# A spiral scan: one row for each term of a sum, split ahead of the turn

## The diff under test

Each of the four possible terms of a group's window (only odd distances carry a coefficient) and the own ring's term keeps a column, and so a row, of its own; nothing is reduced, and the product with `v_sel`, whose rows repeat for each term, does the summing. VectorE splits the terms into a rounded high part, written twice, and a low part before TensorE turns them. ScalarE's copy of 124 rows (96 before) releases the next product. `finish(c - 1)` comes after `neighbours(c)`, and outside the stages with three and four live groups TensorE's `hand_over` comes after `add_sums`. With one group live there are 7 idle products ahead of the turn instead of 8. The two coefficient tables become one, and the setup of `v_rows`, `sel` and `s_rows` follows the new rows.

```diff
-WIN = 7
+WIN = 4
+TERMS = (V_ROWS + 1) * WIN
+OWN_AT, IN_AT, BIAS_AT = 0, 64, 124
...
                 for part, level in HIGH_ROWS_AT.get(c, ()):
-                    n = S_COUNT[part, level]
-                    act.wait_ge(s_turned, n)
-                    act.activation(s_rows[0:96, part, :], psum[0:96, BANKS + part, 0:P], ACT.Copy).then_inc(hi_row, 1)
+                    act.wait_ge(s_turned, S_COUNT[part, level])
+                    act.activation(s_rows[0:BIAS_AT, part, :], psum[0:BIAS_AT, BANKS + part, 0:P],
+                                   ACT.Copy).then_inc(s_ready, 1)
...
             def neighbours(part, level, c):
...
                 dve.wait_ge(y_ready, c + 1)
-                dve.tensor_tensor(win[part][:, 0:n + 1, :], hist[:, g0:g1 + 1, level + 1:level + 1 + WIN],
-                                  coef_in_sb[:, at_in:at_in + (n + 1) * WIN].rearrange("p (g w) -> p g w", w=WIN),
-                                  ALU.mult).then_inc(win_ready, 1)
-                dve.tensor_tensor(blocks(own[part], 0, n),
-                                  thrice(hist[:, g0:g1, PAD + level:PAD + level + 1].rearrange("p g o -> p (g o)"), n),
-                                  thrice(coef_own_sb[:, at_own:at_own + n], n), ALU.mult).then_inc(own_ready, 1)
-                own_ops += 1
-                dve.wait_ge(win_ready, S_COUNT[part, level])
-                dve.tensor_reduce(blocks(inner[part], 0, n + 1),
-                                  win[part][:, 0:n + 1, :].rearrange("p (o g) w -> p o g w", o=1).broadcast_to(
-                                      [P, 3, n + 1, WIN]), axis=AX.X, op=ALU.add).then_inc(in_ready, 1)
-                in_ops += 1
+                dve.tensor_tensor(by_kind[:, :, 0:n].rearrange("p k (g w) -> p k g w", w=WIN),
+                                  hist[:, g0:g1 + 1, level + 1:level + 8:2].rearrange(
+                                      "p (o g) w -> p o g w", o=1).broadcast_to([P, 2, g1 - g0 + 1, WIN]),
+                                  coef_sb[:, at:at + 2 * n].rearrange("p (k g w) -> p k g w", k=2, w=WIN),
+                                  ALU.mult).then_inc(terms_ready, 1)
+                term_ops += 1
...
+                dve.wait_ge(terms_ready, term_ops)
+                rows = columns[part].rearrange("p (k n) -> p k n", n=IN_AT)[:, 0:3:2, 0:3 * TERMS].rearrange(
+                    "p k (r n) -> p k r n", r=3)
+                dve.tensor_copy(rows[:, :, 0:2, 0:n].bitcast(f32r),
+                                by_kind[:, :, 0:n].rearrange("p k (o n) -> p k o n", o=1).broadcast_to(
+                                    [P, 2, 2, n])).then_inc(split_ready, 1)
+                done = 2 * S_COUNT[part, level]
+                dve.wait_ge(split_ready, done - 1)
+                dve.tensor_tensor(rows[:, :, 2, 0:n].bitcast(f32r), by_kind[:, :, 0:n], rows[:, :, 0, 0:n],
+                                  ALU.subtract).then_inc(split_ready, 1)
-            def sum_rows(part, level):
-                turned = psum[:, BANKS + part, 0:P]
-                n = S_COUNT[part, level]
-                dve.wait_ge(hi_row, n)
-                dve.tensor_tensor(s_rows[64:96, part, :], turned[64:96, :],
-                                  s_rows[64:96, part, :].bitcast(f32), ALU.subtract).then_inc(s_ready, 1)
 
             for c in range(TILES):
                 dot(c)
+                for part, level in NEIGHBOURS_AT.get(c, ()):
+                    neighbours(part, level, c)
                 if c:
                     finish(c - 1)
-                for part, level in SUM_ROWS_AT.get(c, ()):
-                    sum_rows(part, level)
-                for part, level in NEIGHBOURS_AT.get(c, ()):
-                    neighbours(part, level, c)
-                for part, level in SUM_ROWS_NOW.get(c, ()):
-                    sum_rows(part, level)
...
             def turn(part, level):
-                a, b = own[part], inner[part]
-                t = psum[0:96, BANKS + part, 0:P]
-                own_n, in_n = SUMS_DONE[part, level]
-                pe.wait_ge(own_ready, own_n)
-                pe.wait_ge(in_ready, in_n)
-
-                pe.matmul(t, a, ident[:, :], start=True, stop=False)
-                pe.matmul(t, b[:, 0:3 * B], shift_sb[:, 0, :], start=False, stop=False)
-                pe.matmul(t, b[:, 1:3 * B + 1], shift_sb[:, 1, :], start=False, stop=True).then_inc(s_turned, 1)
+                col = columns[part]
+                t = psum[0:BIAS_AT, BANKS + part, 0:P]
+                pe.wait_ge(split_ready, 2 * S_COUNT[part, level])
+                pe.matmul(t, col[:, 0:BIAS_AT], ident[:, :], start=True, stop=False)
+                pe.matmul(t, col[:, IN_AT:IN_AT + BIAS_AT], shift_sb[:, 0, :], start=False, stop=False)
+                pe.matmul(t, col[:, IN_AT + WIN:IN_AT + WIN + BIAS_AT], shift_sb[:, 1, :], start=False,
+                          stop=True).then_inc(s_turned, 1)
...
             for c in range(TILES):
-                if c + AHEAD < TILES:
+                n = live(SEQ[c][0])
+
+                if n in (3, 4) and c + AHEAD < TILES:
                     hand_over(c + AHEAD)
                 add_sums(c)
-                alone = live(SEQ[c][0]) == 1
-                if alone:
-                    idle_products(8)
+                if n not in (3, 4) and c + AHEAD < TILES:
+                    hand_over(c + AHEAD)
+                if n == 1:
+                    idle_products(7)
                 for part, level in TURN_AT.get(c, ()):
                     turn(part, level)
-                    if alone:
+                    if n == 1:
                         idle_products(2)
```

More of the change, by code:

```diff
@@ L107, in coef_layout @@
 def coef_layout():
-    at_in, at_own, o_in, o_own = {}, {}, 0, 0
+    at, o = {}, 0
     for level in range(LEVELS - 1):
@@ L113, in coef_layout @@
             if g1 > g0:
[L114 to L120, removed]
+                at[part, level] = o
+                o += 2 * (g1 - g0 + 1) * WIN
+    return at, o
+COEF_AT, N_COEF = coef_layout()
 def wrap_of(level):
@@ L155, in shape_tables @@
     assert len(np.unique(wave_row)) == wave_row.size
-    coef_in = np.zeros((P, N_IN), np.float32)
-    coef_own = np.zeros((P, N_OWN), np.float32)
+    coef = np.zeros((P, N_COEF), np.float32)
     wrap = np.zeros((P, 2, LEVELS // 8), np.float32)
@@ L177, in shape_tables @@
                 d = t - i2
+                at = COEF_AT[part, level] + (g2 - g0) * WIN + (7 - d) // 2
                 if r2 == r:
                     assert d == 1
-                    coef_own[rows, AT_OWN[part, level] + g - g0] = 1.0 / len(near)
+                    coef[rows, at] = 1.0 / len(near)
                 else:
-                    assert r2 == r - 1 and 1 <= d <= WIN and g2 - g == (q == 0)
-                    coef_in[rows, AT_IN[part, level] + (g2 - g0) * WIN + WIN - d] = 1.0 / len(near)
+                    assert r2 == r - 1 and d in (1, 3, 5, 7) and g2 - g == (q == 0)
+                    coef[rows, at + (groups_of(part, t)[1] - g0 + 1) * WIN] = 1.0 / len(near)
     part_i = np.arange(P)
-    sel = np.zeros((P, V_ROWS + 2), np.float32)
+    sel = np.zeros((P, V_ROWS + 5), np.float32)
+    j = part_i % IN_AT
+    term = (j < 3 * TERMS) & (part_i < BIAS_AT)
+    bias_hi, bias_lo = part_i == BIAS_AT, part_i == BIAS_AT + 1
     for i in range(V_ROWS):
-        sel[:, i] = ((part_i < 3 * B) & (part_i % B == i)) | (part_i == 3 * B) | (part_i == 3 * B + 1)
-    sel[:, V_ROWS] = part_i == 3 * B
-    sel[:, V_ROWS + 1] = part_i == 3 * B + 1
+        sel[:, i] = (term & (j % TERMS // WIN == i)) | bias_hi | bias_lo
+    sel[:, V_ROWS:] = np.stack([term & (j // TERMS != 1), term & (j // TERMS == 1), bias_hi, bias_lo,
+                                bias_hi | bias_lo], 1)
     shift = np.zeros((P, 2, P), np.float32)
@@ L193, in shape_tables @@
     shift[part_i[P - B:], 1, part_i[P - B:] - (P - B)] = 1.0
-    return store_row, wave_row, coef_in, coef_own, wrap, sel, shift
-TABLES = ("store_row", "wave_row", "coef_in", "coef_own", "wrap", "sel", "shift")
+    return store_row, wave_row, coef, wrap, sel, shift
+TABLES = ("store_row", "wave_row", "coef", "wrap", "sel", "shift")
 def pair_ops(k):
@@ L230, in build @@
 def build(nc, x, dwk, dwb, pwk, pwb, gamma, beta, mmean, mvar, w1, b1, w2, b2, wy,
-          store_row, wave_row, coef_in, coef_own, wrap, sel, shift, s_pre, s_x, out):
+          store_row, wave_row, coef, wrap, sel, shift, s_pre, s_x, out):
     f32, f32r = mybir.dt.float32, mybir.dt.float32r
@@ L261, in build @@
         v_rows = sb("v_rows", [P, HID])
-        sel_sb = sb("sel_sb", [P, V_ROWS + 2])
+        sel_sb = sb("sel_sb", [P, V_ROWS + 5])
         b2_col = sb("b2_col", [P, 1])
@@ L279, in build @@
         in_relu = Region(relu_rows[:, :, :, :].rearrange("p a b c -> p (a b c)"), R_SLOTS * CK * RROW)
-        coef_in_sb = in_relu.take(N_IN)
-        coef_own_sb = in_relu.take(N_OWN)
+        coef_sb = in_relu.take(N_COEF)
```

(102 more changed lines are left out.)

## The computation

```python
h = relu(x)                                          # (32, 56, 56, 256)
h = depthwise_conv(h, dw_kernel, dilation=2) + dw_bias
h = pointwise_conv(h, pw_kernel) + pw_bias
x = h * inv + (beta - moving_mean * inv)

g = x.reshape(B, h * w, c)
def step(g, inp):
    ci, ni, nm, nc = inp
    local = g[:, ci, :]
    nb = g[:, ni, :]
    neigh = (nb * nm[None, :, None]).sum(axis=1) / nc
    u = jnp.concatenate([local, neigh], axis=-1)
    y_sc = jnp.tanh(u @ w1 + b1) @ w2 + b2
    g = g.at[:, ci, :].set(local + y_sc[:, None] * w_y[None, :])
    return (g, None)
g, _ = jax.lax.scan(step, g, (pidx, nidx, nmask, ncnt))
```

## Where the time went without the edit

| quantity | value |
|---|---|
| time, median of three runs | 4911.14 us |
| the profiled execution's own time | 4917.09 us |
| its span | 4915.3 us |
| TensorE matmul busy | 4548.0 us, 93% |
| VectorE busy | 4007.8 us, 82% |
| ScalarE busy | 2524.1 us, 51% |
| GpSimd busy | 3448.7 us, 70% |
| granted TensorE clock, mean | 0.991 |

### Its profile

The page is one execution under the profiler, slowest core; times in us unless marked ns, Lnnn a source line. Parts: engine busy times, 40 slices in busy tenths (PEclk is TensorE's granted clock), DMA queues, the critical chain, the costliest instruction groups (busy, mean ns, idle before and its releaser), DMA issues.

```text
span 4915.3 us, 62803 instructions
## 1 busy us (share of the span) xinstructions
PE 4548.0 (93%) x19641; PEld 3325.6 (68%) x19641; DVE 4007.8 (82%) x6101; ACT 2524.1 (51%) x4459; POOL 3448.7 (70%) x2480
## 2 busy tenths in 40 slices
PE   4999999999999999999999999988888888887888
PEld 3788878888788887888888878744444444444445
DVE  7888888888886888888888888288888888877753
ACT  4566656666656565666666655433444444333321
POOL 2888888888887888888888888566666655554332
PEclk8999999999999999999999999999999999999999
DMA  4444444444444444444444442499999988876531
GB/s 100 128 137 133 136 131 139 131 136 130 141 130 138 129 136 133 133 138 133 138 131 136 132 138 106 174 310 297 291 314 294 287 272 259 248 228 194 174 126 36
DMA packets 395142, 835.36 MB, mean 170 GB/s; under 512 B 76864, under 2 KB 178496, under 8 KB 394688
## 3 DMA queue, kind: packets, MB, share of 16 engines
q1 hardware_dynamic: 249152, 417.31, 30.9%
q0 software_dynamic: 143408, 411.26, 22.4%
q10 hardware_dynamic: 2256, 2.77, 0.2%
HBM read 419.95 MB, written 425.85 MB: 172 GB/s over the span
## 4 chain that ended last, share of the span: by engine, by line
PE 69%; ACT 9%; DVE 9%; issue 8%; DMA 4%; POOL 1%; SPq 0%; DVEq 0%; POOLq 0%; ACTq 0%
PE psum L887 12%; PE psum L889 12%; PE psum L888 12%; PE psum L871 12%; PE psum L900 9%; DVE psum L733 4%; ACT relu_rows L548 4%; PE psum L860 3%; PE psum L909 3%; DMA out<-dw_rows 2%; PE psum L919 2%; ACT psum L566 1%; PE psum L921 1%; ACT u_hi L571 1%; PE psum L920 1%
## 5 line engine op out<-in xcount | busy, mean ns | idle before, releaser
L658 DVE SCALAR_TENSOR_TENSOR dw_rows<-relu_rows,taps,dw_rows 128x1792 f32<-128x1792 f32 x872 | 1804.2, 2080 | 6.2 <-ACT relu_rows L548 5.2
L448 POOL DMA_INDIRECT s_pre<-eo,wave_idx x784 | 1333.2, 1701 | 251.2 <-issue 220.0
L442 POOL DMA_INDIRECT s_x<-xo,wave_idx x784 | 1217.8, 1553 | 374.9 <-issue 227.2
L461 POOL DMA_INDIRECT out<-dw_rows x897 | 893.8, 996 | 836.6 <-DVE dw_rows L741 602.0
L887 PE MATMUL psum<-w_hi,u_hi 128*128 128x512 f32 x3136 | 1384.1, 441 | 0.0
L889 PE MATMUL psum<-w_hi,u_lo 128*128 128x512 f32 x3136 | 1232.2, 393 | 0.0
L888 PE MATMUL psum<-w_lo,u_hi 128*128 128x512 f32 x3136 | 1225.7, 391 | 0.0
L900 PE MATMUL psum<-dw_rows,ident 128*128 128x512 f32 x1794 | 958.9, 617 | 164.5 <-DVE near L733 158.2
L502 ACT ACTIVATE eo<-psum 128x512 f32<-128x512 f32 x784 | 468.3, 597 | 1226.5 <-PE psum L889 1156.8
L566 ACT ACTIVATE psum<-psum 128x512 f32<-128x512 f32 x897 | 522.1, 582 | 906.4 <-PE psum L909 906.4
L871 PE MATMUL psum<-pw,dw_rows 128*128 128x256 f32 x3136 | 818.8, 384 | 67.1 <-ACT psum L557 55.6
(11 more groups left out here) (92 smaller groups left out, 4011.2 us busy)
## 6 DMA issues: line engine op xcount, KB each, us to landing
dw_rows<-s_pre SPq DMA_DIRECT2D x615, 256.0 KB
x_tok<-x SPq DMA_DIRECT2D x112, 896.0 KB, 6.8
dw_rows<-s_x SPq DMA_DIRECT2D x615, 128.0 KB
dw_rows<-s_pre SPq DMA_DIRECT2D x169, 192.0 KB
dw_rows<-s_x SPq DMA_DIRECT2D x169, 96.0 KB
out<-dw_rows POOLq DMA_INDIRECT x897
s_x<-xo,wave_idx POOLq DMA_INDIRECT x784, 3.2
s_pre<-eo,wave_idx POOLq DMA_INDIRECT x784, 3.5
```

The costliest lines, as they stand in the source:

```text
L442: pool.indirect_dma_start(s_x, bass.IndirectOffsetOnAxis(wave_idx[:, n:n + 1], 0), xo[:, n % XO_SLOTS, :], None, bounds_check=TILES * P - ...
L448: pool.indirect_dma_start(s_pre, bass.IndirectOffsetOnAxis(wave_idx[:, n:n + 1], 0), eo[:, n % EO_SLOTS, :], None, bounds_check=TILES * P - 1,
L461: pool.indirect_dma_start(out_rows, bass.IndirectOffsetOnAxis(store_idx[:, c:c + 1], 0), o_t[:, c % OUT_SLOTS, :], None, bounds_check=OUT_ ...
L658: dve.scalar_tensor_tensor(out=dst, in0=pair_rows(relu_rows, k + ky - 1, c, 2 * kx * NB), scalar=taps[:, c, 3 * ky + kx:3 * ky + kx + 1], ...
```

## Forecast, written ahead of the run

VectorE and the handshakes around it were taken to set the scan's pace, not arithmetic. Savings of 30 + 38 + 28 + 22 = 118 us gave 4,793 us, with a range of 4,745 to 4,855 us.

## Measured

Run time went down by 2.8%.

The kernel after takes 4770.91 us (median of four runs, 4768.68 to 4772.91); the kernel before, beside it on the same chip, took 4908.68 us. The ratio is 0.9718, 95% interval 0.9702 to 0.9735: about 138 us less.

A forecast was written before the change was run, and what follows sets the result against it.

The forecast's parts named there:

- equally costly trio: Scan, VectorE: a product, a rounding copy and a subtraction in strict sequence, about 0.7 us, near the old four operations.
- Seven to five groups live: First three stages of the scan, some 965 us: the DMA leaves little to win, only 30 us saved.
- Four and three groups: Scan stages with four and three chains: dropping the wait gives about 0.17 us a tile, 224 tiles, 38 us.
- Two groups: Scan stage with two chains: a tile falls from 2.63 to 2.2 us, 28 us over 64 tiles.
- One group: Scan stage with one chain: a level of 4.80 us loses net 0.7 us, 32 levels, 22 us.
- The slower side: Scan, VectorE: three dependent operations cost 0.4 us more for each of 414 sets, about 4,930 us; chance of slower 0.05.

## Looking back

### Why the prediction was right, and which of its terms were mis-sized

**The main cause.** The change takes VectorE out of the way between ScalarE's copy of the turned rows and TensorE's product with the sums. Before, VectorE subtracted there, once for each of 414 sets (a set is the sums of one half of the groups for the next level). With an operation of the same form put back between the two (it waits for the copy and releases the product) the kernel took 1.0096 times the kernel before, against 0.9718 for the change as made, and the scan 1766 us against 1586; the kernel before has 1719. Of these 180 us the operation's own work is 45 (the scan takes 1631 us with an operation that waits for no other engine and releases nothing), VectorE standing still for the copy 24 more (1655 us when it waits but releases nothing; only the 16 with four groups live are clear of the scatter of a stage), and the product's waiting for a place late in VectorE's program the other 111. This is the price of the added operation and not the make-up of the gain: the added operation stands behind the next sums, where the subtraction stood ahead of them with two and more groups live, so its path is longer. The new orders of the same change are the smaller part: with all of them undone the scan still took 1598 us. With one group live, though, they are all of it: undone, that stage takes 156 us, as before.

How the gain is made up is read from the traces of before and after. With four and three groups live it is VectorE that stood still. Before, it was idle 40.7 and 18.2 us in these stages ahead of the subtraction, until the copy was there. The windows of the two stages, before and then after (us, then busy time of TensorE, its weight loads, VectorE, ScalarE and GpSimd):

```profile
4150.00:4384.00 234.00, 202.54 (x767) 107.41 (x767) 189.56 (x650) 91.73 (x192) 125.37 (x129) 1.00 0.80 244
4384.00:4584.00 200.00, 159.98 (x674) 91.34 (x673) 154.52 (x555) 73.34 (x160) 93.53 (x97) 1.00 0.66 201
...
4111.00:4311.00 200.00, 192.27 (x768) 114.20 (x767) 184.85 (x585) 91.65 (x191) 133.37 (x129) 1.00 0.90 284
4311.00:4484.00 173.00, 158.30 (x673) 95.87 (x672) 150.86 (x489) 73.60 (x160) 93.50 (x97) 1.00 0.75 230
```

VectorE's work fell by 8 us (344 to 336), its idle time by 53 (90 to 37). With two groups live VectorE did not wait for the copy; there TensorE's product waited for VectorE, as the chain that ended last shows (before; L741 is the finishing step, L797 the subtraction, L909 the product):

```profile
4636.74 0.34 DVE dw_rows L741
4637.08 0.03 issue
4637.11 0.30 DVE u_hi L797
4637.41 0.04 issue
4637.45 0.52 PE psum L909
```

**The direction and the mechanism held.** The forecast was 4,793 us (4,745 to 4,855), by a VectorE operation and its wait that go, and an equally costly trio that comes. The time was 4770.91 us. The four terms below came out at 133 us in place of 118.

**Seven to five groups live: forecast 30 us, measured 28.** The reason given, that the DMA leaves little to win, fits six groups (313 and 312 us, DMA share 0.92 in both). With seven groups 16 us went that the wait does not explain: with it put back that stage still takes 354 us, against 372 in the one trace of before. Before, VectorE stood idle 30 us there ahead of the subtraction; with the operation put back, behind the sums, it did not. Whether that is the 16 us stays open.

**Four and three groups: forecast 38 us, measured 61.** Here a term was mis-sized, and this is the largest error: the wait, put at 0.17 us a tile. The row that the forecast started from has 181.7 us of idle time before 414 subtractions, 0.44 us a set, and these stages have 128 sets in 224 tiles. That is an estimate of 0.25 us a tile, 56 us; the 53 us by which VectorE's idle time fell are 0.24 us a tile. (The forecast read 2.0 us a tile for both stages from a window over their border; they took 1.83 and 2.08.) The forecast also priced the three new operations at 0.7 us a set, as much as all four old ones. With three groups live they hold VectorE for about 0.53 us, until the finishing step (L742) starts:

```profile
4412.67 0.19 DVE near L757
...
4413.20 0.48 DVE dw_rows L742
```

Against the four old operations VectorE's work in the two stages fell by 8 us, 0.07 us a set, where the forecast had nothing. VectorE's own work is what these stages now run at: an added 0.283 us operation that waits for no other engine and releases nothing made them 19 and 20 us longer, against 128 x 0.283 x 2/4 = 18 and 96 x 0.283 x 2/3 = 18 (two sets to four tiles, and to three).

**Two groups: forecast 28 us, measured 20.** The forecast (2.2 us a tile) took VectorE's part out of the round and named no new limit. The new limit is TensorE's loop: product 0.50, hand-over 0.86, turn 0.66, then 0.37 until ScalarE's copy is there, 2.39 us. The hand-over was moved into that loop; with TensorE's old order, where it falls into the wait for the copy, the stage took 138 us instead of 152.

**One group: forecast 22 us, measured 24.** The level went from 4.80 to 4.00 us, by the path that was forecast. The finishing step (0.40) and the idle products with the hand-over (0.47 and 0.86) leave it; ScalarE's copy with its handshakes comes, 0.36 us in the trace where 0.57 was put down. The hand-over with the seven idle products fills TensorE's program without a gap but hardly holds up the turn, as the forecast allowed: the weight load for the turn starts 0.05 us after the last of the three new operations, and from there to the start of the copy 1.01 us pass, 0.94 before. VectorE's new order by itself is worth 8 us (156 against 148, both with TensorE's old order), 0.25 us a level.

**The slower side did not come.** It supposed 0.4 us more for each set from draining VectorE between three dependent operations. From the end of one to the start of the next pass 0.02 to 0.04 us. The Trainium skill, VectorE: DVE Perf Modes, section The DRAIN you can't avoid, says that semaphores between chained VectorE operations cost nothing on top of the flush that every operation has anyway. The trace agrees nearly: 0.02 us from the end of one to the start of the next, where each waits for the one before. A dependence is not free for all that: before, the second product, which waited for no result of the first, started 0.09 us after it though each took 0.16 to 0.18 us; the new operations, which wait, start 0.21 us apart.

**Not forecast:** 11 us of the two profiles' difference lie ahead of the scan, where nothing was changed; the same stage ended at 3181 to 3214 us in the profiles of the experiments, so they lie within the scatter.

### What to carry to other kernels

In a loop that crosses three engines, ask which instruction releases the next one and what stands ahead of it in its engine's program. A small operation on a busy engine can cost more by its place in the program than by its length: put back here, 414 operations of 0.29 us cost 45 us by their work, 24 by standing still and 111 by the late release of the product. Do such work ahead of the crossing, so that the last step belongs to an engine with time to spare, and choose the order of TensorE's independent work stage by stage: behind the product the same hand-over gains 16 us with one group live (with one idle product fewer) and loses 14 us with two.

### What the runs showed of the hardware

The first stage, with the same instructions in six kernels, ended at 3181 to 3214 us, and the kernel before took 4908.68, 4942.79 and 4910.51 us in the three sets of runs. That spread of 34 us is more than some of the effects here, so stages counted from the first dot product compare better than whole times. TensorE's weight load for the turn grew from 162 to 186 ns with 124 columns in place of 96, but the turn still takes 0.22 us a product: the load stays hidden. The rounding copy that writes every high part twice (64 elements a partition) takes 202 ns, no longer than the product of 32 elements (211 ns).
